# Moving GpSimd's weight subtractions to other steps, and both rounds of an expert choice into step 3

## What was changed

The pieces 5 to 18 are listed behind other steps, for ScalarE and GpSimd alike; at the start GpSimd waits ahead of piece 2 until the second chunk's normalised tokens (`xt`) are written; the stores of normalised tokens stand behind other loads; and both rounds of `choose` come at step 3.

```diff
-STORE_AFTER = {6: 1, 7: 2, 8: 3}
-SPLIT_AFTER = {0: (5, 6), 1: (7, 8), 2: (9, 10), 3: (11, 12), 4: (13, 14), 7: (15,), 8: (16,), 9: (17, 18)}
+STORE_AFTER = {7: 1, 11: 2, 13: 3}
+SPLIT_AFTER = {0: (5, 6, 7), 1: (8, 9, 10), 2: (11, 12, 13), 8: (14,), 9: (15, 16), 10: (17, 18)}
@@ GpSimd
                 for n in range(FIRST_PIECES):
+                    if n == 2:
+                        pool.wait_ge(xt_done, 2 * TT)
                     split_piece(n)
@@ VectorE
                     if n == N_SCORES:
-                        choose((0,))
+                        choose((0, 1))
                     if n == N_SCORES + 1:
-                        choose((1,))
                         weigh()
```

## The computation

```python
def ffn(x):                                   # on layernorm(x), T = 2048 tokens
    scores = sigmoid(xf @ gate_w.T)           # 8 experts
    topk_w, topk_idx = top_k(scores, 2)
    topk_w = topk_w / (topk_w.sum(-1) + 1e-20) * 2.5
    shared = silu(xf @ shared_wg.T) * (xf @ shared_wu.T) @ shared_wd.T      # 352 units
    h = silu(xf @ exp_wg[e].T) * (xf @ exp_wu[e].T)                         # 176 units per expert
    routed = sum of topk_w * (h @ exp_wd[e].T) over the two experts of a token
    return shared + routed
x = x + 0.5 * ffn(layernorm(x))
x = x + attention(layernorm(x))               # 16 heads of 16, causal, ALiBi
x = x + 0.5 * ffn(layernorm(x))
```

## Where the time went without the edit

| what | value |
|---|---|
| median of 3 runs | 716.56 us |
| the profiled execution's own time | 713.98 us |
| its span | 712.2 us |
| TensorE busy | 563.4 us (79%) |
| VectorE busy | 422.5 us (59%) |
| ScalarE busy | 296.4 us (42%) |
| GpSimd busy | 302.8 us (43%) |
| GpSimd, one subtraction of 128x704 (`wglo`) | 1.70 us |
| second feed-forward layer, 499 to 526 us: TensorE busy | 12.06 of 27 us |
| the same, 526 to 546 us | 19.06 of 20 us |
| the same, 546 to 560 us | 9.91 of 14 us |
| the same, 560 to 582 us | 22.00 of 22 us |
| the same, 582 to 594 us | 9.41 of 12 us |

### One profiled run, no edit

How to read it: one execution, slowest core, us unless ns; L and a number is a source line. 1 busy time by engine, 2 the same in 40 slices (tenths; PEclk the granted TensorE clock), 3 DMA queues, 4 the chain that set the end, 5 groups by cost and what they waited for, 6 DMA issues and landing times. The chain is left out here.

```text
span 712.2 us, 13001 instructions
## 1 busy us (share of the span) xinstructions
PE 563.4 (79%) x4506; PEld 445.0 (62%) x4506; DVE 422.5 (59%) x1052; ACT 296.4 (42%) x696; POOL 302.8 (43%) x295
## 2 busy tenths in 40 slices
PE   3597979999806659998998989977469797999950
PEld 1366869899705537666557656644247686999940
DVE  5948934555447497846764773702894873544427
ACT  3363325555402206626453561652327233555520
POOL 5265687777608522100200100000425577777740
PEclk9799999999956858999999999968779999999985
DMA  8343123353316896605712750000224203333338
GB/s 254 90 125 92 46 63 109 98 185 99 100 70 193 223 248 174 101 3 176 151 32 90 180 91 2 3 1 0 71 89 122 62 1 88 105 104 103 107 118 310
DMA packets 49709, 76.15 MB, mean 107 GB/s; under 512 B 7312, under 2 KB 29520, under 8 KB 49616
## 3 DMA queue, kind: packets, MB, share of 16 engines
q1 hardware_dynamic: 38448, 47.93, 22.9%
q0 software_dynamic: 10688, 27.28, 14.8%
q10 hardware_dynamic: 512, 0.13, 0.1%
HBM read 46.28 MB, written 29.10 MB: 106 GB/s over the span
## 5 line engine op out<-in xcount | busy, mean ns | idle before, releaser
L1746 DVE TENSOR_REDUCE peak<-psum 128x1 f32<-128x512 f32 x224 | 90.7, 482 | 22.1 <-PE psum L1469 21.6
L1456 PE MATMUL psum<-kx,qx 63*128 63x256 f32 (+2 forms) x256 | 85.5, 415 | 7.0 <-DMA qx<-extended_qk 2.5
L1469 PE MATMUL psum<-mask_b,ident_b 64*128 64x128 bf16 x1024 | 76.8, 231 | 0.9 <-issue 0.9
L1211 POOL DMA_DIRECT2D qx<-extended_qk x16 | 9.4, 592 | 149.8 <-DMA extended_qk<-qklo 137.7
L1369 ACT ACTIVATE probs<-psum 128x896 f32<-128x896 f32 x64 | 58.8, 919 | 22.6 <-PE psum L1469 22.5
L1504 PE MATMUL psum<-qx,kx 64*128 64x512 f32 (+1 forms) x128 | 56.2, 476 | 13.6 <-DMA qx<-neg_peak 5.9
L1456 PEld LDWEIGHTS psum<-kx,qx 63*128 63x128 f32 x256 | 42.4, 199 | 17.0 <-DVE peak L1746 3.9
L1469 PEld LDWEIGHTS psum<-mask_b,ident_b 64*128 64x128 bf16 x1024 | 40.1, 100 | 19.2 <-issue 9.0
L120 PE MATMUL psum<-a_eguhi,a_xnlo 128*128 x156 | 48.5, 353 | 3.2 <-DVE a_xnlo L976 1.5
L120 PE MATMUL psum<-b_eguhi,b_xnlo 128*128 x156 | 47.8, 348 | 3.3 <-DVE b_xnlo L976 1.5
L1591 PE MATMUL psum<-probs,vx 128*32 128x128 f32 (+3 forms) x512 | 44.0, 499 | 1.6 <-DVE peak L1746 1.0
(11 more groups left out here) (362 smaller groups left out, 1817.7 us busy)
## 6 DMA issues: line engine op xcount, KB each, us to landing
extended_qk<-qkhi SPq DMA_DIRECT2D x32, 256.0 KB, 6.0
kx<-extended_qk SPq DMA_DIRECT2D x16, 384.0 KB, 5.6
qx<-extended_qk POOLq DMA_DIRECT2D x16, 384.0 KB, 9.0
extended_qk<-qklo SPq DMA_DIRECT2D x16, 256.0 KB, 6.8
probs<-mixed SPq DMA_DIRECT2D x3, 1024.0 KB, 15.3
raw<-in_wg SPq DMA_DIRECT2D x16, 176.0 KB, 2.5
raw<-in_wu SPq DMA_DIRECT2D x16, 176.0 KB, 2.6
raw<-in_wd SPq DMA_DIRECT2D x16, 176.0 KB
```

Of the source, the lines that this page charges most:

```text
L1211: eng.dma_start(dst.bitcast(F32), extended_qk[b % 2, n, feats].rearrange("(h d) g c -> (d g) h c", d=HD))\
L1456: pe.matmul(psum[:, bank, col:col + keys], qx[q // 2 % 2][u][rows, j, i * P:(i + 1) * P], kx[q // 2 % 2][u][rows, j, 0:keys], start=col == ...
L1469: last[t] = pe.matmul(out, ident_b[half_of(t), h, :], mask_b[half_of(t), h, which, :], start=False, stop=h == 1, skip_group_check=True)
L1746: last = nc.vector.reduce_max(peak[:, at:at + 1], psum[:, ring[m % len(ring)], col:col + (i + 1) * P], AX_X)
```

## On the chip

New time over old: 1.014, so slower.

| | before | after |
|---|---|---|
| median | 715.27 us (713.12 to 717.57) | 725.04 us (723.49 to 726.83) |
| ratio | | 1.014, interval 1.0101 to 1.0180 |
| profiled execution's own time, and span | 713.98 us, 712.2 us | 723.49 us, 721.7 us |
| TensorE, VectorE, GpSimd busy | 563.4, 422.5, 302.8 us | 568.1, 414.8, 299.9 us |

A forecast was written before the change was run, and what follows sets the result against it. In the two feed-forward layers TensorE is either full or held up by another engine. Per layer -1.8 - 4.1 + 3.3 + 3.0 = +0.4 us, twice that +0.8, giving 717.4 us, 709.5 to 725 in 8 cases of 10.

The forecast's parts named there:

- 1.8 gained at the start: Statistics at the layer's start: holding back pieces 2 to 4 saves 4.3 us of VectorE delays, about 2.5 given back.
- 4.1 gained at the count of the chosen experts: Step 5: TensorE's 4.09 us wait for the choice goes, with both rounds ahead.
- 3.3 lost by the early lists: Steps 1 and 2: three pieces a step in a ring of four; TensorE stands about 3.3 us for the last logits.
- 3.0 lost at the tail: Layer's end: pieces 17 and 18 (1.7 and 1.28 us) precede the last hidden part, which TensorE gets 3.0 us later.
- the clock about even, one idle stretch being traded for another: TensorE's clock in each feed-forward layer: about even, with nothing added to the +0.4 us sum.
- 723 us: Slower case: near 723 us if the new idle stretches cost TensorE its clock as well; chance of slower 0.33.

The follow-up runs named there:

- the change without its tail: The changed kernel with pieces 14 and 15 behind step 7, 16 behind step 8, 17 and 18 behind step 9: 717.50 us, ratio 1.0029.

## Looking back

### Why the prediction was wrong

The main cause: the change puts the last two weight pieces (subtractions of 1.7 and 1.3 us) between the first gathers and the last hidden part in GpSimd's queue. That alone, in the kernel before, took it from 714.3 to 726.3 us (ratio 1.016). The changed kernel took 725.0 us (ratio 1.014); with these two pieces back in their old place, and pieces 14 to 16 moved up so that none stands in the way, it took 717.5 us (ratio 1.0029, 0.9984 to 1.0073). The prediction had said 717.4 us, 709.5 to 725, and no change. Its sum for a layer was +0.4 us: 1.8 gained at the start, 4.1 gained at the count of the chosen experts, 3.3 lost by the early lists and 3.0 lost at the tail. The traces show +4.3 and +6.2.

**The failed step: "3.0 us later" for the tail.** This was the term for pieces 17 and 18 ahead of the last hidden part. The place and the wait were right: TensorE stood 3.16 us for that part in the second layer, where it had stood 0.39, and 2.66 in the first, where it had stood 0.42. What hung on the wait was left out. From the first gathered tokens to the last block the layers took 4.7 and 6.4 us more. In the second layer that divides into 2.8 us of wait, 1.2 us up to the first block (the same matmul 0.41 us in place of 0.28) and 2.3 us in the blocks; the granted clock was 0.50, the 1.2 GHz level, from about 594.5 to 608 us, where it had been 1.00 (2.4 GHz) before. In the first layer it was at that level for some 14 us, and for some 3 before. Ahead of those down matmuls TensorE had done next to nothing for 4.9 us: a wait of 1.34 us for the gather, two transposes, the wait of 3.16. The prediction said "the clock about even, one idle stretch being traded for another". It kept the clock off its sum and named 723 us as a way for it to come in; that was the way it went. The share of the clock is read from the traces; no run took the clock away and left the wait, and with the choice alone moved the clock was low at this place for some 10 and 7 us without any longer wait.

The Trainium skill, on the page "TensorE: Matmul & The Clock Gate", section "Loop structure matters more than you think", says "Whether your matmuls stay warm is determined by your loop nest", and its bad case is a loop with a long wait ahead of every matmul. The trace agrees: behind waits 2.2 and 2.8 us longer, the low clock lasted some 14 us and the layers lost 4.7 and 6.4 us.

**"With both rounds ahead, that wait goes" (4.1 us a layer): half wrong.** Both rounds of the choice of experts in step 3 were to end TensorE's wait of 4.1 us at the count. It went, and TensorE stood 2.95 us in the first layer and 2.56 in the second just ahead of it. The sum of chunk 0 stands behind the choice in VectorE's order, and the down matmuls of step 3 need it. The prediction followed the data that the count needs, and not the next thing in VectorE's queue that TensorE needs. With the choice alone moved, the kernel was not faster: 716.6 against 714.3 us (ratio 1.0037, 1.0005 to 1.0068).

**The early lists, 3.3 us: right in size, half wrong in cause.** Three pieces a step were to make TensorE stand 3.3 us for the last logits. Two waits grew in the second layer of the changed kernel: 1.3 us for the last logits, by the late loads, as forecast; and 2.1 us (2.87 in place of 0.81) for chunk 2's tokens, because the third piece ran on GpSimd under VectorE's normalisation of chunk 3, which took 5.36 us in place of 3.37. With the lists and the stores of tokens alone moved, the kernel took 719.3 us against 715.4 (ratio 1.0053, 1.0014 to 1.0092); the share of the stores is open.

**The start, 1.8 us gained a layer: right.** TensorE turned chunk 1's second half 2.2 us sooner in each layer, and the wait at the start alone made the kernel 4.7 us faster, 709.6 against 714.3 us, 2.3 us a layer. The mechanism is the one named: VectorE's small operations stand until GpSimd's subtraction ends (1.22, 2.35 and 1.18 us, and 0.17 once GpSimd waits). The Trainium skill says on the page "SBUF — State Buffer", section "Who interferes with whom", that a VectorE instruction with two SBUF inputs contends with a GpSimd instruction that reads SBUF, that a `tensor_scalar` can do so too, and that a `tensor_reduce` never does on this chip; the loser blocks until the other is done. The trace agrees for all three: the operations of 1.22 and 2.35 us are `tensor_scalar`, the one of 1.18 has two inputs, and in the changed kernel, under GpSimd's pieces at 550.9 to 553.8 us, a reduction took 0.28 us as elsewhere, and the two-input comparison behind it 1.97, in place of 0.29.

Up to the first gathered tokens the prediction had -2.6 us a layer and the traces show -0.4 and -0.2; behind them it had +3.0 and they show +4.7 and +6.4. So of the 9.7 us that the sum missed over both layers, 4.6 lie in the early steps, where TensorE's new waits just ahead of the count (5.5 us) took back most of the gain forecast there, and 5.1 at the tail.

### What to carry to other kernels

Work moved in an in-order queue must be judged by what stands right behind its new place, and by whether the matmul engine waits for that; where such a wait adds to another one, price the matmuls behind it at the low clock as well (here 0.41 us in place of 0.28 each). Where a change has several parts, time them one by one: here one line (the wait at the start) gave 0.7%, and it was buried under a part that cost 1.6%.

### What the runs showed of the hardware

The clock at the start of the blocks was not settled by the waits ahead of it alone (TensorE's last three: for a gather, for the last hidden part, for the first block's tokens): with 1.30, 0.36 and 1.31 us the granted clock over the next 10 us was 0.74 (choice alone moved, second layer), and with 1.28, 0.39 and 1.51 us it was 1.00 (kernel before, second layer). The blocks took 1.8 us longer with it. In the kernel before's own first layer, with 1.26, 0.42 and 1.51 us, it did fall to 0.50, from about 102.3 to 105.8 us. Single executions spread by more than half a per cent: the change without its tail ran from 711.5 to 722.1 us in 10 executions, the kernel before on the same chip from 711.2 to 720.8 in 19. In the former the mean granted clock was 0.914 in the shortest and 0.888 in the longest.
